# Softmax-weighted messages of a graph layer: exponentials kept in PSUM and multiplied from there, in four steps

**Profile.** The page is one execution under the profiler, slowest core; times in us unless marked ns, Lnnn a source line. Parts: engine busy times, 40 slices in busy tenths (PEclk is TensorE's granted clock), DMA queues, the critical chain, the costliest instruction groups (busy, mean ns, idle before and its releaser), DMA issues.

```text
span 1224.7 us, 20881 instructions
## 1 busy us (share of the span) xinstructions
PE 956.5 (78%) x6178; PEld 753.8 (62%) x6178; DVE 1069.8 (87%) x1376; ACT 651.6 (53%) x1462; POOL 872.4 (71%) x851
## 2 busy tenths in 40 slices
PE   0005888888888888988888889888788789798884
PEld 0004675767575776757666667667576667577572
DVE  7937897999898998989989899899899899899872
ACT  4503464655555565555656565555556465555553
POOL 6457777777777777777777777777777777777700
PEclk9999898899998999999999999999999999999997
DMA  9351545454544444444535445454545355454400
GB/s 254 145 171 52 139 125 139 126 153 125 146 128 138 127 136 135 128 139 126 158 106 158 136 127 142 124 143 125 148 111 157 109 155 138 122 141 124 122 24 8
DMA packets 173443, 159.53 MB, mean 130 GB/s; under 512 B 19811, under 2 KB 151411, under 8 KB 173411
## 3 DMA queue, kind: packets, MB, share of 16 engines
q1 hardware_dynamic: 146819, 104.66, 29.3%
q0 software_dynamic: 26592, 54.51, 16.5%
HBM read 148.81 MB, written 10.29 MB: 130 GB/s over the span
## 4 chain that ended last, share of the span: by engine, by line
POOL 27%; PE 25%; DVE 15%; issue 14%; ACT 11%; DMA 6%; ACTq 1%; DVEq 0%; POOLq 0%; SPq 0%
POOL S L491 27%; PE DN L974 6%; PE DN L976 6%; DMA S<-hn_rows,gidx 5%; PE MT L967 4%; ACT MM L554 4%; DVE zM L761 3%; DVE MM L768 3%; PE MT L965 2%; ACT S L547 2%; DVE S L785 2%; PE zM L954 2%; ACT MM L511 1%; ACT ex L565 1%; PE PM L998 1%
## 5 line engine op out<-in xcount | busy, mean ns | idle before, releaser
L491 POOL DMA_INDIRECT S<-hn_rows,gidx x831 | 839.9, 1011 | 269.6 <-issue 247.8
L974 PE MATMUL DN<-OH,ex 128*128 128x128 f32 x1662 | 329.3, 281 | 1.9 <-DVE S L790 1.9
L976 PE MATMUL DN<-OH,S 128*128 128x128 f32 x1662 | 327.4, 279 | 0.0
L974 PEld LDWEIGHTS DN<-OH,ex 128*128 128x128 f32 x1662 | 259.9, 197 | 3.6 <-DVE S L790 3.4
L976 PEld LDWEIGHTS DN<-OH,S 128*128 128x128 f32 x1662 | 258.7, 196 | 0.0
L761 DVE TENSOR_TENSOR_SCAN zM<-cap,MM,zM 128x1920 f32<-128x1920 bf16 (+1 forms) x56 | 234.1, 4180 | 13.0 <-PE zM L954 10.7
L768 DVE TENSOR_TENSOR_SCAN MM<-cap,zM 128x1920 f32<-128x1920 bf16 (+1 forms) x56 | 230.2, 4111 | 1.9
L967 PE MATMUL MT<-MM,negI 128*128 128x512 f32 (+1 forms) x444 | 227.7, 596 | 0.0
L565 ACT ACTIVATE ex<-MT 128x512 f32<-128x512 f32 x222 | 121.3, 567 | 157.2 <-PE MT L967 157.2
L954 PE MATMUL zM<-ident,MM 128*128 128x128 f32 x831 | 121.6, 291 | 80.4 <-ACT MM L554 80.1
L785 DVE TENSOR_TENSOR S<-S 128x1024 f32<-128x1024 f32 (+1 forms) x112 | 123.7, 1146 | 68.5 <-DMA S<-hn_rows,gidx 67.0
(11 more groups left out here) (106 smaller groups left out, 848.0 us busy)
## 6 DMA issues: line engine op xcount, KB each, us to landing
S<-in_edge_attr SPq DMA_DIRECT2D x55, 960.0 KB, 6.1
cap<-cap_row SPq DMA_DIRECT2D x56, 480.2 KB, 4.0
S<-hn_rows,gidx POOLq DMA_INDIRECT x831
xw<-xh_rows SPq DMA_DIRECT2D x56, 64.0 KB, 1.9
hw<-hn_rows SPq DMA_DIRECT2D x56, 64.0 KB
out_rows<-res SPq DMA_DIRECT2D x56, 64.0 KB
S<-in_x SPq DMA_DIRECT2D x4, 768.0 KB, 7.0
xh_rows<-S SPq DMA_DIRECT2D x4, 768.0 KB, 3.3
```

Source lines behind the costliest of these rows:

```text
L491: gp.indirect_dma_start(S[:, c.row, j, :], None, hn_dram[:, :], bass.IndirectOffsetOnAxis(ap=gidx[:, c.slot, j:j + 1], axis=0)).then_inc(s ...
L974: pe.matmul(DN[:, 0:P], ex[:, c.par, j, :], OH[:, c.par, j, :], start=(j == 0), stop=(j == c.tiles - 1), skip_group_check=True)
L976: ins = pe.matmul(DN[:, P:2 * P], S[:, c.msg, j, :], OH[:, c.par, j, :], start=False, stop=(j == c.tiles - 1), skip_group_check=True)
```

**Old kernel.**

| what | value |
|---|---|
| median of 3 runs | 1227.6 us |
| profiled execution, its own time | 1226.52 us |
| its span | 1224.7 us, mean granted TensorE clock 0.961 |
| busy PE / VectorE / ScalarE / GpSimd | 956.5 / 1069.8 / 651.6 / 872.4 us |
| VectorE waiting for gathered rows (line 785) | 67.0 us, 17 times |
| VectorE waiting for the hidden copy (line 822) | 21.4 us, 20 times |
| starts of row additions, one run of turns | 703.40, 722.80, 741.23, 759.74, 781.44 us |
| chain that ended last, by engine | POOL 27%, PE 25%, DVE 15%, issue 14%, ACT 11%, DMA 6% |

**Reference program.**

```python
h = relu(layernorm(x))
hn = relu((h - bn_mean) * rsqrt(bn_var + BN_EPS) * bn_weight + bn_bias)
msg = relu(hn[src] + edge_attr) + EPS
logits = msg * t
seg_max = segment_max(logits, dst)
ex = exp(logits - seg_max[dst])
denom = segment_sum(ex, dst)
agg = segment_sum(msg * ex / (denom[dst] + 1e-16), dst)
y = (agg + hn) @ W1 + b1
y = relu(layernorm(y) * ln_weight + ln_bias)
out = x + h + y @ W2 + b2
```

**Modification.** ScalarE writes each exponential in place over the gap in PSUM. VectorE multiplies the messages by it from PSUM, in four steps (one for each group) instead of two, placed between other work of the turn. PE may overwrite an `MT` bank once the product that reads it is done (it was: once the exponential is done). The copy in SBUF that the denominators' matmuls read is made by ScalarE besides: for groups 0 and 1 by a second exponential ahead of the one in place, for groups 2 and 3 by a copy after the second half of the logits. `sums` waits for these copies too.

```diff
@@ -561,9 +562,18 @@
             def exponentials(c, groups):
                 for g in groups:
                     a, b = c.spans[g]
+                    m = MT[g % 2][:, 0:(b - a) * P]
                     act.wait_ge(s_mT, c.k * GROUPS + g + 1)
-                    act.activation(ex[:, c.par, a:b, :].rearrange(tiles_flat), MT[g % 2][:, 0:(b - a) * P], ACT.Exp,
-                                   scale=-1.0).then_inc(s_exp, 1)
+                    if g < 2:
+                        act.activation(ex[:, c.par, a:b, :].rearrange(tiles_flat), m, ACT.Exp, scale=-1.0).then_inc(s_exs, 1)
+                    act.activation(m, m, ACT.Exp, scale=-1.0).then_inc(s_exp, 1)
+
+            def store_exponentials(c, groups):
+                for g in groups:
+                    a, b = c.spans[g]
+                    act.wait_ge(s_p, c.k * GROUPS + g + 1)
+                    act.activation(ex[:, c.par, a:b, :].rearrange(tiles_flat), MT[g % 2][:, 0:(b - a) * P],
+                                   ACT.Copy).then_inc(s_exs, 1)
 
             def merge_copy(c):
                 act.wait_ge(s_sum, c.k + 1)
@@ -628,6 +638,8 @@
                     hidden_copy(m.k, m.par)
                 if n.exists():
                     logits(n, 1)
+                if c.exists():
+                    store_exponentials(c, range(2, c.groups))
                 if m.exists():
                     hidden_scale(m.k, m.par)
                     hidden_normalise(m.k, m.par)
@@ -784,10 +796,11 @@
                 for a, b in c.halves:
                     v.tensor_tensor(S[:, c.msg, a:b, :], S[:, c.msg, a:b, :], S[:, c.row, a:b, :], ALU.add).then_inc(s_add, 1)
 
-            def weight(c, n):
-                for a, b in c.halves[n:n + 1]:
-                    v.wait_ge(s_exp, c.k * GROUPS + -(-b // 4))
-                    v.tensor_tensor(S[:, c.msg, a:b, :], S[:, c.msg, a:b, :], ex[:, c.par, a:b, :], ALU.mult).then_inc(s_p, 1)
+            def weight(c, g):
+                for a, b in c.spans[g:g + 1]:
+                    v.wait_ge(s_exp, c.k * GROUPS + g + 1)
+                    v.tensor_tensor(S[:, c.msg, a:b, :], S[:, c.msg, a:b, :],
+                                    MT[g % 2][:, 0:(b - a) * P].rearrange("p (j c) -> p j c", c=H), ALU.mult).then_inc(s_p, 1)
 
             def merge(c, nb):
                 v.wait_ge(s_mcp, c.k + 1)
@@ -855,23 +868,27 @@
                     carry_gap(c)
                 if n.exists():
                     add_rows(n)
+                if c.exists():
+                    weight(c, 0)
                 if m.exists():
                     merge(m, nb)
                 if w.exists():
                     finish(w.k, w.par, w.u % XW)
+                if c.exists():
+                    weight(c, 1)
                 if m.exists():
                     wait_own(s_mrg, m.k + 1)
                     aggregate(m.k, base)
+                if c.exists():
+                    weight(c, 2)
+                if m.exists():
                     mlp_input(m.k)
+                if c.exists():
+                    weight(c, 3)
                 if n.exists():
                     onehot(n)
-                if c.exists():
-                    weight(c, 0)
                 if m.exists():
                     hidden_stats(m.k, m.par)
-                if c.exists():
-                    weight(c, 1)
-                if m.exists():
                     hidden_moments(m.k)
                     hidden_guess(m.k)
             add_rows(Chunk(0, 0))
@@ -959,7 +976,7 @@
                     pe.wait_ge(s_scan, c.k + 1)
                 for g in groups:
                     a, b = c.spans[g]
-                    wait_count(pe, s_exp, c.k * GROUPS + g - 1)
+                    wait_count(pe, s_p, c.k * GROUPS + g - 1)
                     m = MT[g % 2]
                     for j in range(a, b):
                         pe.matmul(m[:, (j - a) * P:(j - a + 1) * P], Mb[:, c.par, j * P:(j + 1) * P], ident[:, :],
@@ -968,7 +985,8 @@
                               start=False, stop=True, skip_group_check=True).then_inc(s_mT, 1)
 
             def sums(c):
-                pe.wait_ge(s_p, 2 * c.k + 2)
+                pe.wait_ge(s_p, c.k * GROUPS + c.groups)
+                pe.wait_ge(s_exs, c.k * GROUPS + c.groups)
                 wait_count(pe, s_mrg, c.k)
                 for j in range(c.tiles):
                     pe.matmul(DN[:, 0:P], ex[:, c.par, j, :], OH[:, c.par, j, :], start=(j == 0), stop=(j == c.tiles - 1),
```

More of the change, by code:

```diff
@@ L186, in build @@
         s_fac = sem("carry_factor_ready")
-        s_exp = sem("exp_done")
+        s_exp = sem("exp_done_in_psum")
+        s_exs = sem("exp_stored")
         s_p = sem("weighted_msg_ready")
```

**After the run.** The edit cost 1.8% of the run time.

The changed kernel takes 1250.13 us (median of 4 runs, 1249.95 to 1250.32) against 1227.5 us of the kernel before in the same runs: ratio 1.0176, 95% interval 1.0148 to 1.0205. It is slower by 22.6 us.

The account below looks back on a forecast made before the run. The chain through ScalarE, VectorE and PE, grown to 20.3 us a turn, was to bound the kernel over the gathers' 19.2; against 19.6 before, 0.65 us for 56 turns adds 36 us: 1264 us, range 1222 to 1294.

Parts of the forecast that it names:

- the copies: ScalarE, behind the second logits: two added copies of 0.5 us, for which PE's sums wait, making them about 2 us later.
- the reserve of the turn: VectorE, PE and ScalarE: a turn without a gather wait takes 18.4 to 18.5 us, leaving 1.2 us of reserve.
- The gathers' pace sets the mean turn before: GpSimd: 15 gathers a chunk at 1.31 us each give 19.6 us; the SBUF operand's removal saves 0.3 to 0.45 us.
- The relief brings nothing: GpSimd's gathers fall to 19.2 us a chunk, but both loops run to 20.3 us a turn, so no gain.
- The second exponentials delay the rectifications by 0.5 us: ScalarE: two exponentials for each first group, 0.5 us more each; VectorE waits about 0.6 us for group 0, 0.3 for group 1.
- The perceptron's input comes 2.9 us later: VectorE does two more weightings before it; ScalarE's hidden copy waits, and the second logits end about 1.9 us later.
- both loops end at 20.3 us: The loops through the forward scan and through PE's sums, both delayed, each run to 20.3 us a turn.
- Against 19.6 us a turn before: Whole kernel: 20.3 against 19.6 us costs 0.65 us in each of 56 turns, 36 us.
- The strongest way to the other side: ScalarE hides second writes in waits, chain grows under 0.8 us, gathers set about 1205 us; 0.21 for faster by over 0.5%.

**Why the prediction was right, and which sizes were off.**

The forecast was: slower, 1264 us in a range of 1222 to 1294. Measured were 1250.1 us. The rise is 22.6 us where 36 were forecast. The direction and the main mechanism were right, one step (the copies) was not, and some 7 us of the rise had no term in the forecast.

The main cause of the result: ScalarE's second exponentials for groups 0 and 1, each ahead of the exponential in place that everything waits for. Left out by themselves, they gave 28.6 us back, more than the whole loss: the kernel took 1221.5 us in place of 1250.1, measured in other rounds (27.5 us, if each is set against the kernel before in its own rounds). They could cost that much because the new order of VectorE's work had already used up the reserve of the turn. With the new order alone, exponentials and products in SBUF, the kernel took 1229.1 us, but its turn had grown from 18.4 to about 19.5 us, against gathers that needed 19.5. With products from PSUM, but without second exponentials and copies, the turn was as long, and VectorE never waited for gathered rows from 200 us on: so it is not the gathers that set it.

- *The gathers' pace sets the mean turn before (19.6 us), and the product's second SBUF operand slows it by 0.3 to 0.45 us a chunk.* Right. With that operand alone read from PSUM, gathers went from 1011 to 987 ns, 0.36 us a chunk, and the kernel took 1207.4 us, 1.8% less than before. In the changed kernel the gathers are at 967 ns. The Trainium skill, "SBUF — State Buffer", section "Who interferes with whom", states that a VectorE instruction with two SBUF inputs contends with a GpSimd instruction that reads SBUF, and one with at most one such input, outside the two-port modes, does not. The traces agree: begun 0.75 us into a product from SBUF a gather took 1.29 us, begun 0.76 us into the same product from PSUM 0.95.
- *The relief brings nothing, since the other chain becomes longer than the gathers' pace.* Right: VectorE's waits for rows almost ended (67.0 to 20.4 us), GpSimd's share of the chain that ended last fell from 27% to 3%, and the time rose all the same.
- *The second exponentials delay the rectifications by 0.5 us; VectorE waits about 0.6 us for group 0 and 0.3 for group 1.* Right: 0.52 us, and waits of 0.72 and 0.29 us.
- *The perceptron's input comes 2.9 us later, and the hidden copy drags the second logits 1.9 us with it.* The mechanism was right, the size was off. Counted from the start of PE's first gap of the turn, the input came at 6.98 instead of 4.17 us, 2.8 later, but the second logits ended only 1.54 later. I had kept the 2.1 us from the input's start to the end of PE's two products (648.47 to 650.55); it took 1.65 (655.90 to 657.55), because PE was no longer held up by the last gap group. That this wait lies on the path is shown: with the input computed one place earlier the kernel took 1234.3 us in place of 1250.1.
- *The copies behind the logits make the sums late; both loops end at 20.3 us.* The first half was wrong. The sums did start 1.56 us later (10.96 us after the first gap, 9.40 before), but with the transposes behind the late logits. The copies carry next to nothing: leaving them out as well took the kernel without second exponentials from 1221.5 to 1219.3 us. The turn came out at 20.1.
- *Against 19.6 us a turn before, so 0.65 us for each of 56 turns, 36 us.* From the first forward scan to the last the mean was 19.77 us before and 20.08 after. The difference was forecast as 0.65 us and measured as 0.31, or 17.0 us. These are the mis-sized terms of the sum: about 0.2 in the turn after and 0.2 in the turn before. The other 6.8 us between the two profiled executions arose behind the last forward scan, where VectorE waits for exponentials with nothing to fill the time and the perceptron's input comes 5.6 us later. The forecast had no term for it, and that the total came nearer to 36 us than the turns did is luck.
- *The strongest way to the other side, a chain that grows by under 0.8 us.* It grew by 1.7 us, from 18.4 to 20.1. Without the second exponentials and without any copy it still grew by about 1.1 us, and the kernel was at 1219.3 us, not at 1205.

**What to carry to other kernels.**

Where two loops run side by side, relief for the one that ends last is worth at most its distance to the other, and what it is bought with must not be added to the other. Here the reserve was 1.2 us a turn; the new order took 1.1 and the second exponentials 0.5. When a result is needed in two places, write first the one that others wait for. After a reordering, look at each small operation that has moved behind a large one: the perceptron's input, 0.28 us of work, cost 13 to 16 us through the engine that waited for it.

**What the runs showed of the hardware.**

A VectorE operation with two operands in SBUF holds up a gather that begins during it, and the gather then ends at a fixed time after that operation, whenever it had begun. Between 200 and 1000 us of the kernel before, 112 of 610 gathers lasted over 0.97 us instead of 0.94. They ended 2.02 to 2.05 us after the start of the 128x1024 product or row addition during which they had begun (3 of the 112 began during the second of two additions, and ended 3.05 to 3.08 us after the start of the first), and 1.88 to 1.90 us after the start of a 128x896 product. The products take 1.21 and 1.08 us, so the gather ends some 0.8 us after them. With the new order alone, products of 128x512 from SBUF take 0.69 us, and the gathers begun during them end about 1.51 us after their start. A gather begun 0.05 us into an addition took 1.99 us, one begun 1.06 us into it 0.99. No gather begun during a product from PSUM was longer than 0.97 us, in the kernel whose products alone read PSUM and in the changed one. So the gathers' mean moves with the phase of the turn: from 967 to 994 ns between kernels whose VectorE operations have the same operands.

The granted clock fell behind waits of PE of very different length. In the kernel before it was at 0.50 after PE had waited 3.80 us for gathered rows and the work behind them, and that turn took 24.24 us although VectorE had waited only 3.93 us. In the kernel with the perceptron's input and the one-hot ahead of the products of groups 2 and 3, waits of 0.90 and 0.51 us went before such a fall, in each of six long turns. The length of the waits does not decide alone: in the kernel with only the perceptron's input moved up, waits of 0.90 us and 0.35 to 0.40 us stand in six turns between 200 and 1000 us, and the clock fell in two of them. The changed kernel, with its regular turns, has a mean granted clock of 0.988 against 0.961. The Trainium skill, "TensorE: Matmul & The Clock Gate", section "What's actually happening", puts it as "the default state is throttled, and activity releases the throttle". The rows around the long wait agree: 0.50 from 390 to 394 us, when PE had just begun to work again, and 1.00 from 396 us on.
